# Ids broadcast by DMA and copied to PSUM by ScalarE, a first duo picked 256 wide, and results stored as rows

## What was changed

- The ids of two tables of a duo form one set of 512 words. ScalarE's queue loads a set by DMA onto all 128 partitions, and ScalarE copies it, with the cast from int32 to float, into a PSUM bank, from which VectorE compares as before. The spreads, the selector and VectorE's id casts are gone.
- All duos, the first too, are picked 256 wide, in eight picks of two halves. The opening's order of picks and turns is rewritten for that.
- The 2048 results are turned by one transpose on TensorE, copied by VectorE and stored with one DMA of 16 rows of 512 bytes; before there were two stores of single words.
- Half of the last tile's four scratch stores are issued from ScalarE's queue.

```diff
-ITEMS = 2 * PICKS + (DUOS - 1) * PICKS
+ITEMS = DUOS * PICKS
+SETS = ITEMS // 2
...
-OPENING = ("p p t0 p p t1 p p t2 p p p t3 p t4 p D p n0 p p n1 p p n2 p p n3 n4 p").split()
-OPENED = OPENING.count("p") - 2 * PICKS
+OPENING = "p p t0 p t1 p p t2 p t3 p t4 p D n0 p p n1 p p n2 n3 p n4 p".split()
+OPENED = OPENING.count("p") - PICKS
...
-        ids_raw = sb("ids_raw", [PICKS, 2, COLS], I32)
-        ids_f = sb("ids_f", [PICKS, 2, COLS], F16)
-        sel = sb("sel", [PICKS, PICKS], F16)
+        ids_all = sb("ids_all", [P, 2, 2 * COLS], I32)
         y = sb("y", [P, TILES])
+        y_rows = sb("y_rows", [TILES, P])
...
-                for j in range(LANES):
+                for j in range(LANES if t < TILES - 1 else LANES // 2):
                     sp.dma_start(scratch[u % 2, i, j], dots[j * FEATS:j * FEATS + LEFT, i, j, :, :]).then_inc(stored[i], 16)
...
-            with nc.allow_non_contiguous_dma(reason="2048 results, one word each"):
-                sp.wait_ge(y_ready, TILES - 1)
-                sp.dma_start(out[:, 0:TILES - 1], y[:, 0:TILES - 1]).then_inc(y_stored, 16)
-                sp.wait_ge(y_ready, TILES)
-                sp.dma_start(out[:, TILES - 1:], y[:, TILES - 1:]).then_inc(y_stored, 16)
-            sp.wait_ge(y_stored, 32)
+            sp.wait_ge(y_rows_ready, 1)
+            sp.dma_start(out, y_rows[:, :]).then_inc(y_stored, 16)
+            sp.wait_ge(y_stored, 16)
...
-            def spread(m):
-                u, i, k = item(m)
-                at, width = (i * P, P) if i is not None else (0, COLS)
-                pe.wait_ge(ids_ready, u + 1)
-                pe.matmul(ids_ps[m % 2][:, 0:width], sel[:, k:k + 1].broadcast_to([PICKS, P]), ids_f[:, u % 2, at:at + width],
-                          start=True, stop=True).then_inc(spread_done, 1)
...
+                for half in range(2):
+                    pe.wait_ge(onehot_done, 2 * m + half + 1)
+                    for c in range(HALF):
                         for part in range(2):
+                            mm = pe.matmul(pick_ps[m % 2][:, 0:COLS], parts[:, k, part, half * HALF + c, :],
+                                           onehot[:, (2 * m + half) % 4, c, :],
+                                           start=(half == 0 and c == 0 and part == 0),
+                                           stop=(half == 1 and c == HALF - 1 and part == 1))
                     mm.then_inc(pick_done, 1)
...
+            pe.wait_ge(y_ready, TILES)
+            pe.transpose(feat_ps[0][0:TILES, 0, :], y[:, :], ident[:, :]).then_inc(y_turned, 1)
...
+                dve.wait_ge(ids_out, m // 2 + 1)
+                ids = ids_ps[m // 2 % 2][:, m % 2 * COLS:(m % 2 + 1) * COLS]
+                for half in range(2):
+                    if m >= 2:
+                        dve.wait_ge(pick_done, 2 * m + half - 3)
+                    nc.vector.tensor_tensor(onehot[:, (2 * m + half) % 4, :, :],
+                                            ids.unsqueeze(1).broadcast_to([P, HALF, COLS]),
+                                            row_of[:, half * HALF:(half + 1) * HALF].unsqueeze(2).broadcast_to([P, HALF, COLS]),
                                             ALU.is_equal).then_inc(onehot_done, 1)
...
+            dve.wait_ge(y_turned, 1)
+            nc.vector.tensor_copy(y_rows[:, :], feat_ps[0][0:TILES, 0, :]).then_inc(y_rows_ready, 1)
...
+            def load_ids(e):
+                if e >= SETS:
+                    return
+                if e >= 2:
+                    act.wait_ge(ids_out, e - 1)
+                act.dma_start(ids_all[:, e % 2, :], ids_in[e].partition_broadcast(P)).then_inc(ids_here[e % 2], 16)
+
+            def take_ids(e):
+                if e >= SETS:
+                    return
+                if e >= 2:
+                    act.wait_ge(onehot_done, 4 * (e - 1))
+                act.wait_ge(ids_here[e % 2], 16 * (e // 2 + 1))
+                nc.scalar.copy(ids_ps[e % 2][:, :], ids_all[:, e % 2, :]).then_inc(ids_out, 1)
...
+                act.wait_ge(pick_done, 2 * m + 2)
+                for i in range(2):
+                    last = nc.scalar.copy(feats[:, (2 * u + i) % 3, :, f], pick_ps[m % 2][:, i * P:(i + 1) * P])
                 last.then_inc(pick_out, 1)
+                if m % 2 == 1:
+                    take_ids((m + 3) // 2)
+                else:
+                    load_ids(m // 2 + 3)
...
-            act.dma_start(ids_raw[:, 0, :], ids_in[:, 0:COLS]).then_inc(ids_here[0], 16)
+            load_ids(0)
+            load_ids(1)
             act.dma_start(small[:, :], small_in).then_inc(small_here, 16)
             act.dma_start(b2_w3[:, :, :], b2_w3_in.partition_broadcast(P)).then_inc(small_here, 16)
+            take_ids(0)
+            take_ids(1)
+            load_ids(2)
...
+            act.wait_ge(dots_out, GROUPS * TILES)
+            for j in range(LANES // 2, LANES):
+                act.dma_start(scratch[(DUOS - 1) % 2, 1, j], dots[j * FEATS:j * FEATS + LEFT, 1, j, :, :]).then_inc(stored[1], 16)
```

More of the change, by code:

```diff
@@ L10 @@
 F32 = mybir.dt.float32
-F16 = mybir.dt.float16
 F32R = mybir.dt.float32r
@@ L67 @@
 DMAS_IN = [sum(len(pieces(LEFT - x)) for x in xs) for xs in LEFTS]
-ITEMS = 2 * PICKS + (DUOS - 1) * PICKS
[L73 to L85, removed]
+ITEMS = DUOS * PICKS
+SETS = ITEMS // 2
+assert PICKS % 2 == 0
 def items_of(u):
-    return range(PICKS * (u + 1), PICKS * (u + 2))
+    return range(PICKS * u, PICKS * (u + 1))
 UNITS = DUOS + 1
@@ L139, in build @@
         parts = sb("parts", [P, PICKS, 2, CHUNKS, DIM], F32R)
-        onehot = sb("onehot", [P, 4, HALF * COLS], F32R)
+        onehot = sb("onehot", [P, 4, HALF, COLS], F32R)
         row_int = sb("row_int", [P, CHUNKS], I32)
@@ L168, in build @@
         ident_ready = sem("ident_ready")
-        sel_zero = sem("sel_zero")
-        sel_ready = sem("sel_ready")
         row_int_ready = sem("row_int_ready")
         row_of_ready = sem("row_of_ready")
-        ids_ready = sem("ids_ready")
+        ids_out = sem("ids_out")
         whole_ready = sem("whole_ready")
@@ L179, in build @@
         feat_out = [sem("feat_out_act"), sem("feat_out_dve")]
-        spread_done = sem("spread_done")
         onehot_done = sem("onehot_done")
@@ L192, in build @@
         y_ready = sem("y_ready")
+        y_turned = sem("y_turned")
+        y_rows_ready = sem("y_rows_ready")
         y_stored = sem("y_stored")
@@ L228, in load_dense_t @@
                 sp.dma_start(dense_t[:, u % 2, :], dense_t_in[:, u * COLS:(u + 1) * COLS]).then_inc(dense_t_here[u % 2], 16)
-            def load_ids(u):
-                sp.dma_start(ids_raw[:, u % 2, :], ids_in[:, u * COLS:(u + 1) * COLS]).then_inc(ids_here[u % 2], 16)
             sp.dma_start(idx[:, :], idx_in).then_inc(idx_here, 16)
@@ L241, in _ @@
             sp.dma_start(w2[:, :, :], w2_in).then_inc(w2_here, 16)
-            load_ids(1)
             load_dense_t(0)
@@ L257, in _ @@
                     load_dense(t + 2)
-                if i == 0 and u + 2 < DUOS:
-                    sp.wait_ge(ids_ready, u + 1)
-                    load_ids(u + 2)
                 if i == 0 and 1 <= u < DUOS - 1:
@@ L272, in _ @@
                         load_pairs(sp, v, c, LEFTS[c] if v + 1 < UNITS else LEFTS[c][0::2])
-            with nc.allow_non_contiguous_dma(reason="2048 results, one word each"):
-                sp.wait_ge(y_ready, TILES - 1)
-                sp.dma_start(out[:, 0:TILES - 1], y[:, 0:TILES - 1]).then_inc(y_stored, 16)
-                sp.wait_ge(y_ready, TILES)
-                sp.dma_start(out[:, TILES - 1:], y[:, TILES - 1:]).then_inc(y_stored, 16)
-            sp.wait_ge(y_stored, 32)
+            sp.wait_ge(y_rows_ready, 1)
+            sp.dma_start(out, y_rows[:, :]).then_inc(y_stored, 16)
+            sp.wait_ge(y_stored, 16)
         @block.gpsimd
         def _(pool):
-            nc.gpsimd.memset(sel[:, :], 0.0).then_inc(sel_zero, 1)
             nc.gpsimd.memset(ident[:, :], 0.0).then_inc(ident_zero, 1)
             nc.gpsimd.iota(row_int[:, :], pattern=[[1, CHUNKS]], base=0, channel_multiplier=CHUNKS).then_inc(row_int_ready, 1)
-            pool.wait_ge(sel_zero, 1)
-            nc.gpsimd.affine_select(out=sel[:, :], in_=sel[:, :], compare_op=ALU.not_equal, fill=1.0, base=0,
-                                    pattern=[[-1, PICKS]], channel_multiplier=1).then_inc(sel_ready, 1)
             pool.wait_ge(ident_zero, 1)
@@ L314, in turn @@
                 mm.then_inc(feat_done, 1)
-            def spread(m):
-                u, i, k = item(m)
-                at, width = (i * P, P) if i is not None else (0, COLS)
-                pe.wait_ge(ids_ready, u + 1)
-                pe.matmul(ids_ps[m % 2][:, 0:width], sel[:, k:k + 1].broadcast_to([PICKS, P]), ids_f[:, u % 2, at:at + width],
-                          start=True, stop=True).then_inc(spread_done, 1)
             def pick(m):
-                u, i, k = item(m)
-                width = P if i is not None else COLS
-                each = CHUNKS // ops_of(m)
```

(41 more changed lines are left out.)

## The computation

```python
e = jnp.stack([tbl_0[ids[:, 0]], ..., tbl_25[ids[:, 25]]], axis=1)
combined = jnp.concatenate([dense[:, None, :], e], axis=1)          # (2048, 27, 128)
inter = jnp.einsum('bfd,bgd->bfg', combined, combined)[:, IU0, IU1] # 351 pairs
h = jnp.concatenate([dense, inter, dense], axis=1)                  # (2048, 607)
h = jnp.maximum(h @ W_top1 + b_top1, 0.0)                           # 512
h = jnp.maximum(h @ W_top2 + b_top2, 0.0)                           # 256
y = h @ W_top3                                                      # (2048, 1)
```

## Where the time went without the edit

| | before |
|---|---|
| time, median of 3 | 453.26 us (449.6 to 453.75) |
| profiled execution: time, span | 451.71 us, 449.9 us |
| busy PE / DVE / ACT / POOL, share of the span | 92% / 44% / 37% / 61% |
| chain that ended last: PE, SP queue, DMA | 81%, 9%, 5% |
| moved by DMA | 36.43 MB, mean 81 GB/s |

### One profiled run, no edit

How to read it: one execution, slowest core, us unless ns; L and a number is a source line. 1 busy time by engine, 2 the same in 40 slices (tenths; PEclk the granted TensorE clock), 3 DMA queues, 4 the chain that set the end, 5 groups by cost and what they waited for, 6 DMA issues and landing times.

```text
span 449.9 us, 7742 instructions
## 1 busy us (share of the span) xinstructions
PE 412.9 (92%) x2968; PEld 379.1 (84%) x2968; DVE 199.9 (44%) x234; ACT 164.5 (37%) x349; POOL 272.9 (61%) x297
## 2 busy tenths in 40 slices
PE   2999999997999999999999999999999999975761
PEld 2999999986999899989988999899989998865651
DVE  4763228492239513951396048704780464020100
ACT  4741142531443344334433543353334343401410
POOL 6777777777577767777777777767777770000000
PEclk9999999999999999999999999999999999995956
DMA  8922232242224232522242234323432341020110
GB/s 268 410 69 53 54 91 55 55 114 60 77 69 109 63 86 67 114 62 78 72 112 64 68 89 108 68 56 96 108 67 54 96 105 24 1 44 4 32 17 0
DMA packets 44504, 36.43 MB, mean 81 GB/s; under 512 B 33268, under 2 KB 36532, under 8 KB 44468
## 3 DMA queue, kind: packets, MB, share of 16 engines
q0 software_dynamic: 9216, 18.89, 16.2%
q1 hardware_dynamic: 34197, 16.69, 13.7%
q10 hardware_dynamic: 1055, 0.35, 0.5%
HBM read 30.35 MB, written 5.55 MB: 80 GB/s over the span
## 4 chain that ended last, share of the span: by engine, by line
PE 81%; SPq 9%; DMA 5%; issue 2%; ACT 1%; DVE 0%; ACTq 0%; DVEq 0%
PE pick_ps L342 32%; PE dot_both L367 23%; PE dot_both L383 8%; SPq L216 8%; PE feat_ps L313 7%; PE dot_both L412 5%; PE ids_ps L322 3%; PE dot_both L378 3%; DMA scratch<-dots 2%; DMA pairs<-scratch 2%; PE ids_ps L412 1%; SPq L254 1%; DMA dots<-in_picked 1%; ACT dots L639 1%; PE pick_ps L383 0%
## 5 line engine op out<-in xcount | busy, mean ns | idle before, releaser
L297 POOL DMA_INDIRECT rows<-in_tbl,idx x288 | 271.9, 944 | 97.0 <-issue 83.8
L342 PE MATMUL pick_ps<-onehot,parts 128*128 128x256 f32 (+1 forms) x1152 | 183.2, 311 | 0.0
L507 DVE TENSOR_TENSOR onehot<-ids_ps,row_of 128x1024 fp32r<-128x1024 f32 x128 | 151.2, 1221 | 70.7 <-PE ids_ps L322 69.7
L342 PEld LDWEIGHTS pick_ps<-onehot,parts 128*128 128x128 f32 x1152 | 160.7, 211 | 8.2
L367 PE MATMUL dot_both<-feats 128*107 128x104 f32 x1024 | 105.4, 264 | 0.9 <-ACT feats L605 0.8
L367 PEld LDWEIGHTS dot_both<-feats 128*107 128x107 f32 x1024 | 103.6, 175 | 2.8 <-ACT feats L605 1.0
L629 ACT COPY feats<-pick_ps 128x128 f32<-128x128 f32 x128 | 45.0, 456 | 134.0 <-PE pick_ps L342 122.6
L639 ACT COPY dots<-dot_both 107x416 f32<-107x416 f32 x128 | 64.8, 506 | 38.0 <-PE dot_both L367 37.5
L492 DVE COPY feats<-feat_ps 128x512 f32<-128x512 f32 (+1 forms) x40 | 26.5, 662 | 103.4 <-PE feat_ps L313 103.4
L383 PE MATMUL dot_both<-pairs,w1p 120*128 120x256 f32 (+3 forms) x192 | 47.7, 382 | 17.2 <-DMA pairs<-scratch 17.2
L383 PEld LDWEIGHTS dot_both<-pairs,w1p 120*128 120x128 f32 (+1 forms) x192 | 36.4, 200 | 23.6 <-DMA pairs<-scratch 19.1
(11 more groups left out here) (30 smaller groups left out, 66.8 us busy)
## 6 DMA issues: line engine op xcount, KB each, us to landing
scratch<-dots SPq DMA_DIRECT2D x64, 84.5 KB
rows<-in_tbl,idx POOLq DMA_INDIRECT x288, 2.5
dots<-in_picked SPq DMA_DIRECT2D x6, 512.0 KB, 9.2
feats<-in_picked SPq DMA_DIRECT2D x2, 512.0 KB, 12.3
rows<-in_dense SPq DMA_DIRECT2D x16, 64.0 KB
dense_t<-in_dense_t SPq DMA_DIRECT2D x8, 128.0 KB
w1p<-in_w1p SPq DMA_DIRECT2D x1, 768.0 KB, 14.2
w<-in_w SPq DMA_DIRECT2D x1, 512.0 KB, 14.1
```

What stands on the lines that cost most here:

```text
L297: pool.indirect_dma_start(out=rows[:, t % 2, slot, :], out_offset=None, in_=tables[f][:, :], in_offset=bass.IndirectOffsetOnAxis(ap=idx[:, ...
L342: mm = pe.matmul(pick_ps[m % 2][:, 0:width], parts[:, k, part, op * each + c, :], here[:, c, :], start=(op == 0 and c == 0 and part == 0), ...
L507: nc.vector.tensor_tensor(onehot[:, o % 4, :].rearrange("k (c s) -> k c s", c=each), ids_ps[m % 2][:, 0:width].unsqueeze(1).broadcast_to([ ...
```

## On the chip

The kernel now needs 7.9% less time.

| | before | after |
|---|---|---|
| time, median | 452.7 us (449.6 to 453.75, 4 runs) | 416.28 us (415.16 to 417.58, 4 runs) |
| ratio after / before | | 0.9207 (95% interval 0.915 to 0.9264) |
| span of the profiled execution | 449.9 us | 413.5 us |
| PE busy | 412.9 us (92%) | 361.6 us (87%) |
| chain: PE, SP queue, DMA | 81%, 9%, 5% | 52%, 23%, 11% |

The kernel became 36.4 us faster by its median, and 36.4 us by the span.

The account below looks back on a forecast made before the run. TensorE's order of work was taken to set the end; 20 us from the opening, 10 to 12 from spreads and 5 from the store sum to about 36, capped by GpSimd's gathers: 417 us predicted, range 407 to 431.

Parts of the forecast that it names:

- The opening: Before the first dots: 8 picks of 256 columns replace 16 of 128, first dots at 46 to 53 us, together 20 us gained.
- the 4.0 us for every wide pick: On TensorE in the opening: a 256-wide pick put at 4.0 us at the slow pace, against 2.11 us measured later.
- VectorE needs nearly 4.0 us for a pick: On VectorE in the opening: two compares of 1.22 us and the subtraction per wide pick take nearly as long as TensorE's 4.0 us.
- Three more picks of the next duo done ahead: Before the second dots: six wide picks instead of eight mixed ones, with three more of the next duo done; within the 20 us.
- The spreads: On TensorE: the remaining 56 spreads of 0.21 us leave, 12 us, counted as 10 to 12 us because VectorE is nearly full.
- The store: At the end: turn, small copy and 16-row store take about 3.5 us instead of 8.0 us, 5 us saved with 0.4 of queue.
- The cap by the gathers: On GpSimd: a gather stream of 356 us can't shrink; tile 14's turns have some 30 us slack, capping about where the sum ends.
- The other side: Ids by DMA and ScalarE copy stall VectorE's compares 1.3 us for each of 32 sets: 42 us lost, 459 us; slower 0.02.

## Afterwards

### Why the prediction was right, and where a step of it was not

**The main cause.** In the kernel before TensorE ran at about half its later pace for the first 55 us (16 narrow matmuls took 3.60 us there and 1.93 us behind the first dots). With matmuls of 256 columns in place of 128 it reached its full pace within the first two picks (6.19 us for the two, 2.15 us for a later one). With only the first duo picked 256 wide the time fell from 453.3 to 433.6 us, which is 19.7 us of the 37.0 us down to the changed kernel's 416.3 (beside which the kernel before took 452.7 us). With nothing changed in the kernel before but that each narrow matmul streams its 128 columns twice, so that TensorE streams more, the time fell nearly as far, to 435.1 us. The two kernels' runs overlap (432.7 to 436.1 and 432.6 to 435.6 us), so that half as many picks brought nothing that can be told from the scatter.

**The rest.** The store as rows, with the last scratch stores on two queues, took off another 7.1 us (433.6 to 426.5), and the ids path the last 10.2 us (426.5 to 416.3). These are differences in the order in which the parts were added; only the opening was measured by itself. Of what the ids path brought, the profiled executions place 3.0 us ahead of the second dots (62.75 us with spreads, 59.75 us without) and 8.3 us in the five duos from the third dots on (229.1 us for them with spreads, 220.8 us without).

**The opening: right size, wrong reason.** The prediction took the slow pace of the opening as given, put a wide pick at 4.0 us, had the gain come from half as many picks, and placed the first dots at 46 to 53 us, with 20 us gained in all. A wide pick measured 2.15 us, and the first dots start at 38.9 us. The step that failed is the 4.0 us for every wide pick, the slow pace taken to last: with the columns doubled only the first 16 matmuls were slow (3.44 us), and from the next on they took 2.11 us. That 20 us came out all the same (19.7 us with the opening alone, 20.0 us at the third dots of the changed kernel) is luck, since other things made up for it:

- The first pick starts later, at 12.1 us (9.2 before). VectorE makes four compares before it subtracts for the first table, and they start only at 6.1 us, behind the broadcast load and ScalarE's copy of the ids. With the opening picked wide alone VectorE makes the same four compares first, but from 3.2 us on, and the first pick starts at 9.2 us as before. (In that run TensorE waited instead, at 33.5 us, 2.5 us for the next duo's ids.)
- Between the first pick and the first dots VectorE and ScalarE now hold TensorE up: from 12 to 39 us VectorE, with compares and the subtractions that split the tables, was busy 25.6 of 27 us, and TensorE 21.0 us, where before TensorE was busy all of it. The prediction had said that VectorE needs nearly 4.0 us for a pick there.
- Three more picks of the next duo done ahead were counted as a gain, and bring little: the first layer waits for the pairs, which are on their way from the second dots on. The kernel with doubled columns has three wide picks done by then and the one with a wide opening six; their third dots start at 96.1 and 95.1 us.
- At the second dots the gain is 22.5 us (82.24 to 59.75), at the third 20.0 us (112.32 to 92.29). 2.5 us were given back on the way, 2.1 us of them in the first layer behind the wait for pairs (8.0 us, 5.9 before).

The compares ahead of the first pick, in the chain of waits of the kernel after:
```profile
6.10 3.79 DVE onehot L460 x4
```
and with the opening picked wide alone, with the first pick:
```profile
3.20 3.97 DVE onehot L507 x4
...
9.20 2.04 PE pick_ps L342 x8
```
The chain of waits in the first layer, in the kernel after:
```profile
84.28 1.22 PE dot_both L340 x2
85.50 0.85 PE dot_both L335 x2
86.35 2.48 PE dot_both L340 x6
```
and in the kernel before:
```profile
106.42 0.70 PE dot_both L383 x2
107.12 0.43 PE dot_both L378 x2
107.55 1.30 PE dot_both L383 x6
```
The same six matmuls took 2.48 us in the kernel after, behind idle stretches of 0.8 and 4.0 us, and 1.30 us in the kernel before, behind one of 2.9 us. The windows of the kernel after show that the granted clock fell there, while in the kernel before it stayed at 1.00 (us, PE busy, PEclk, DMA share, GB/s):
```profile
78.00:81.00 3.00, 1.50 (x6) 1.00 0.54 134
81.00:84.00 3.00, 0.00 (x0) 0.63 0.25 59
84.00:88.00 4.00, 3.72 (x9) 0.50 0.19 53
88.00:92.00 4.00, 4.00 (x19) 0.92 0.18 53
```
A granted clock of 0.50 is the lower of TensorE's two levels, 1.2 against 2.4 GHz.

**The spreads: the price of one was too low, and not all of it could be had.** The prediction took 0.21 us for a spread, 12 us in all, and counted 10 to 12 us. The ids path is worth 10.2 us, so the sum holds, but by two errors that offset each other, which again is luck. A spread stands in the middle of a pick, and the second half of the pick starts anew behind it. One pick in the chain of the kernel before:
```profile
184.07 0.95 PE pick_ps L342 x8
185.02 0.21 PE ids_ps L322
185.23 1.15 PE pick_ps L342 x8
```
and one in that of the kernel after:
```profile
192.07 1.92 PE pick_ps L298 x16
```
2.31 us against 1.92 us: a spread cost 0.39 us, nearly double. Against that, the first layer now waits for pairs, 5.8 us in five duos of the steady part, where before it waited 0.3 us. From one duo's first dots to the next it took 45.74 us before (158.04 to 203.78) and takes 43.95 us after (136.24 to 180.19): 1.79 us gained of the 3.1 us that eight spreads cost. The chain of the kernel after goes in each duo through the round trip of the dots by scratch and through SyncE's queue, which issues 29 loads one after the other:
```profile
200.36 0.51 ACT dots L602
...
202.08 2.54 DMA scratch<-dots
204.67 0.31 SPq L200
...
215.65 0.46 SPq L200
216.15 2.09 DMA pairs<-scratch
```
From the last eviction to the pairs' landing it takes 17.9 us (200.36 to 218.24), 11.4 us of it in issues (204.67 to 216.11). That the next saving on TensorE would be lost in this wait is argued from the chain and was not tried.

**The store: right, a little low.** 5 us were predicted: 3.5 us for a turn, a copy and a store of rows, in place of the 8.0 us in which the last words landed. From the last product with the third layer's weights (441.4 us before, 411.1 us after) to the span's end the stretch fell from 8.5 to 2.4 us, 6.1 us. Turn, copy and store together took those 2.4 us, 1.4 us of it the landing. The DMA of the last 128 words was issued at 441.4 us, while the store of the other 1,920 words, issued at 434.5 us, had not landed yet (10.4 us). The Trainium skill, in "DMA: Bandwidth & Descriptors" under Specifications, gives 512 bytes as the least transfer for line rate; the rows stored here are 512 bytes each, and the trace agrees in direction, 1.4 us for 8 KB against 8.0 us for 0.5 KB in words, though it does not part the words' size from the store ahead of them.

**The cap by the gathers held off.** The prediction had GpSimd's stream of gathers cap the gain about where the sum of the gains ends. The last gather of tile 14 is issued at 341.3 us, and its last turn starts at 346.3 us; before the two were 346.3 and 376.9 us. TensorE has eaten 25.6 us of its slack of 30.6 us, but waited for rows only once, 3.4 us at tile 2. GpSimd itself waits 1.8 us for TensorE's turns, 11.5 us before.

**The other side came once.** Broadcast ids that stall the compares were the strongest way to a slower kernel, at 1.3 us for each of 32 sets. VectorE waited 4.7 us for ScalarE's ids at the start, which put off the first pick by 2.9 us; later it never did. ScalarE's busy time rose from 164.5 to 179.8 us, the copies of ids being 23.0 us. The first gather also waited longer for its list of indices, 3.9 us; in the kernel before and in all runs with spreads it waited 1.7 us.

### What to carry to other kernels

Before work is taken off an engine, compare the duration of the same instruction in two stages: here four turns took 0.87 us in the opening of the kernel before and 0.44 us later, and that told more than a TensorE busy without a break did. The slow stage here was cured by the shape of its matmuls, without less work: doubling the columns took 18 us off. And follow the gain to the next wait: picks done ahead, and more than a third of what the spreads cost (5.8 of 5 times 3.1 us), went into the wait for the pairs' round trip. Where work moves to another path, look also at when its first result comes: the broadcast ids put the first pick off by 2.9 us.

### What the runs showed of the hardware that was not expected

- With narrow picks back to back, TensorE was busy without a break from 9 to 55 us and its pace did not rise. 16 matmuls of 128 columns and a weight load each took 3.60 us throughout. With 256 columns the pace rose during the first 16 matmuls (3.44 us) and was 2.11 us from then on. In the kernel before it rose during the first dots (7.45 us, where the second took 6.38 us), and the narrow picks behind them took 1.93 us, so they kept the full pace there.
- The profile's granted clock is 1.00 in all of that slow stretch, though every matmul in it takes nearly twice its later time. The windows of the kernel before (us, PE busy, PEclk, DMA share, GB/s):

```profile
9.00:16.00 7.00, 7.00 (x33) 1.00 1.02 415
...
48.00:55.00 7.00, 7.00 (x34) 1.00 0.21 53
55.00:63.00 8.00, 8.00 (x69) 1.00 0.21 55
```
The DMA share falls from 1.02 to 0.21 while the pace stays, and with the columns doubled the pace rose under the same loads, so the tables' loads are not what slows it. That the slow stretch is the lower clock level is argued from the factor of nearly two, and not shown by the record. The Trainium skill, in "TensorE: Matmul & The Clock Gate", Part 1, says that the throttled clock is the default and that activity releases it; if the slow stretch is that clock, the trace agrees for the wide picks, whose pace rose, and differs for the narrow ones, whose pace did not rise in 46 us of unbroken matmuls.
